# A mixture-of-experts tower: half 1's projections ahead of half 0's last router chunks, the slot table inside half 1's router, and the joint projection in three rounded passes

### Which function is being tuned?

```python
h = silu(patches @ W1 + b1) @ W2 + b2
n = layernorm(h)
scan = exclusive_scan(sigmoid(log_decay), n @ B_w.T @ C_w.T)   # over the 16 patches
h = h + sigmoid(n @ gate_w.T + gate_b) * scan
n = layernorm(h)
probs = softmax(gelu(n @ rW1 + rb1) @ rW2 + rb2)
w, idx = top_k(probs, 2)
for e in range(4):                       # only tokens that chose e count
    out += (gelu(n_e @ We1[e] + be1[e]) @ We2[e] + be2[e]) * w_e
return h + out
```

### What does the change do?

The calls are reordered on every engine. TensorE does projections 4 to 7 and half 1's scan sums before and around router chunks 2 and 3; logits 0 to 3 follow them, and the table matmul stands between router chunks 6 and 7. `wcat` and the transposed rows are split into high and low parts, and the projection is three rounded passes. The low part of expert 2's second matrix is made by negating its high part and adding the matrix from memory with an accumulating DMA. VectorE makes the low parts of experts 1 and 3, GpSimd only that of expert 0. The low part of the first tile is made before the second half's ranking.

```diff
-    PB = (4, 5, 6, 7, 2, 3, 7, 1)
+    PB = (4, 5, 6, 7, 2, 3, 6, 7)
-    RB = (6, 7, 1, 6, 6, 7, 1, 4)
+    RB = (6, 7, 1, 2, 6, 7, 1, 4)
...
@@ GpSimd
+            def w2e_add(part):
+
+                s = slice(4 * part, 4 * part + 4)
+                pool.wait_ge(w2e_negated, part + 1)
+                nc.gpsimd.dma_start(w2e_lo[:, 2, s], we2[2].rearrange("(c p) n -> p c n", p=P)[:, s, :],
+                                    accum_op=ALU.add).then_inc(w2e_summed, 16)
...
-            w2e_low(0, 0)
-            w2e_low(0, 1)
+            w2e_low(0)
+            w2e_low(1)
             inverse_deviation(3)
-            w2e_low(1, 0)
+            w2e_add(0)
+            w2e_add(1)
...
             gather(0)
             gather(1)
-            w2e_low(1, 1)
-            w2e_low(2, 0)
             gather(2)
-            w2e_low(2, 1)
             gather(3)
@@ ScalarE
-                    nc.scalar.activation(hT1[:, k, c, :], bank[T1B[k][c]][:, :], ACT.Copy).then_inc(hT1_ok, 1)
+                    hi_part(hT1_hi[:, k, c, :], bank[T1B[k][c]][:, :], hT1_ok)
...
+            def w2e_negate(part):
+
+                s = slice(4 * part, 4 * part + 4)
+                act.wait_ge(w2e_in[2], 16)
+                hi_part(w2e_hi[:, 2, s], w2e_raw[:, 2, s], w2e_rounded)
+                act.wait_ge(w2e_rounded, part + 1)
+                nc.scalar.activation(w2e_lo[:, 2, s], bf(w2e_hi[:, 2, s]), ACT.Copy, scale=-1.0).then_inc(w2e_negated, 1)
...
             router(0)
+            w1e_high(3, 0)
+            router(1)
+            w1e_high(3, 1)
+            w2e_high(0, 0)
             gates(4)
-            router(1)
-            w1e_high(3, 0)
+            w2e_high(0, 1)
             gates(5)
+            w2e_high(1, 0)
+            gates(6)
+            w2e_high(1, 1)
+            gates(7)
             router(2)
-            w1e_high(3, 1)
+            w2e_negate(0)
             router(3)
-            gates(6)
-            w2e_high(0, 0)
-            gates(7)
-            w2e_high(0, 1)
-            w2e_high(1, 0)
-            w2e_high(1, 1)
+            w2e_negate(1)
             normalise(1)
...
+            xg_high(0, 0)
             table(3, ACT.Exp)
@@ VectorE
             deviation(0)
+            dve.wait_ge(wcat_hi_ok, 1)
+            lo_part(wcat_lo[:, :, :], wcat[:, :, :], wcat_hi[:, :, :], wcat_ok)
+            for c in range(DC):
+                dve.wait_ge(hT1_ok, c + 1)
+                lo_part(hT1_lo[:, 0, c, :], bank[T1B[0][c]][:, :], hT1_hi[:, 0, c, :], hT1_lo_ok)
             x_low(1, 3)
...
             deviation(0)
+            shifts(0)
             embedded(1)
-            shifts(0)
             deviation(1)
             xT_low(0)
+            for c in range(DC):
+                dve.wait_ge(hT1_ok, DC + c + 1)
+                lo_part(hT1_lo[:, 1, c, :], bank[T1B[1][c]][:, :], hT1_hi[:, 1, c, :], hT1_lo_ok)
             project(4)
             project(5)
+            project(6)
+            residual(2)
+            project(7)
...
+            w2e_low(1, 0, 3)
+            residual(3)
+            dve.wait_ge(h2_ok, 4)
+            deviation(1)
+            w2e_low(1, 1, 4)
+            shifts(1)
...
-            project(6)
             choose(0)
             count_up(0, mask_a_ok)
-            residual(2)
-            project(7)
-            residual(3)
-            dve.wait_ge(h2_ok, 4)
-            deviation(1)
             first_positions()
-            shifts(1)
+            xT_low(1)
             first_slots()
-            xT_low(1)
             first_tiles()
...
+            xg_low(0, 0)
             choose(1)
             count_up(1, mask_ok)
-            xg_low(0, 0)
             second_weights()
@@ TensorE
-                    ins = T.matmul(bank[PB[g]][:, :], hT1[:, k, c, rows(g % 4)], wcat[:, c, :], start=c == 0,
-                                   stop=c == DC - 1)
+                    ins = three(bank[PB[g]][:, :], hT1_hi[:, k, c, rows(g % 4)], hT1_lo[:, k, c, rows(g % 4)],
+                                wcat_hi[:, c, :], wcat_lo[:, c, :], c == 0, c == DC - 1)
...
             embed(1, 5)
+            pe.wait_ge(gate_ok, 4)
+            keep_warm(3, 7)
             second_layer(1)
             transpose_xn(0)
             transpose_h(1)
             router(0)
             router(1)
             project(4)
+            project(5)
+            project(6)
+            sum_up(2)
+            project(7)
             router(2)
+            sum_up(3)
+            router(3)
             logits(0)
-            project(5)
-            router(3)
             logits(1)
             logits(2)
-            project(6)
             logits(3)
-            sum_up(2)
-            project(7)
+            keep_warm(5, 6)
             pe.wait_ge(mask_a_ok, 1)
...
-            sum_up(3)
             transpose_xn(1)
+            keep_warm(4, 5)
             router(4)
             router(5)
             logits(4)
             router(6)
             logits(5)
-            router(7)
-            logits(6)
-            keep_warm(8, 3)
-
             for a in range(2 * GH):
                 pe.wait_ge(onehot_a_ok, a // GH + 1)
                 ins = T.matmul(bank[0][:, 0:NAP], ohlo_a[:, a, :], tabrhs_a[:, a, :], start=a == 0, stop=a == 2 * GH - 1)
             ins.then_inc(table_a_done, 1)
+            router(7)
+            logits(6)
             logits(7)
-            keep_warm(8, 3)
+            keep_warm(4, 3)
```

More of the change, by code:

```diff
@@ L73, in tower @@
     wcat = place("wcat", [DC, 2 * D], 128)
+    wcat_hi = place("wcat_hi", [DC, 2 * D], 132, f32r)
+    wcat_lo = place("wcat_lo", [DC, 2 * D], 128, f32r)
+    hT1_lo = place("hT1_lo", [2, DC, HT], 136, f32r)
     powers = place("powers", [DC, SEQ], 207.25)
@@ L113, in tower @@
     gate = place("gate", [G, D], 187.75)
-    hT1 = place("hT1", [2, DC, HT], 195.75)
+    hT1_hi = place("hT1_hi", [2, DC, HT], 195.75, f32r)
     power_cols = place("power_cols", [DC, P], 199.75)
@@ L191, in tower @@
     w1e_hi_ok, w1e_ok = sem("w1e_hi_ok"), sem("w1e_ok")
-    w2e_last_ok, w2e_hi_ok, w2e_ok = sem("w2e_last_ok"), sem("w2e_hi_ok"), sem("w2e_ok")
+    w2e_hi_ok, w2e_pool_ok, w2e_dve_ok = sem("w2e_hi_ok"), sem("w2e_pool_ok"), sem("w2e_dve_ok")
+    w2e_rounded, w2e_negated, w2e_summed = sem("w2e_rounded"), sem("w2e_negated"), sem("w2e_summed")
     embed_done, silu_done = sem("embed_done"), sem("silu_done")
@@ L198, in tower @@
     hT1_done, hT1_ok, decay_ok = sem("hT1_done"), sem("hT1_ok"), sem("decay_ok")
+    hT1_lo_ok, wcat_hi_ok, wcat_ok = sem("hT1_lo_ok"), sem("wcat_hi_ok"), sem("wcat_ok")
     proj_done, weighted_ok, gate_in_ok, gate_ok = sem("proj_done"), sem("weighted_ok"), sem("gate_in_ok"), sem("gate_ok")
@@ L290, in w1e_low, with w2e_low, rw1_low @@
                 ins.then_inc(w1e_ok, 1)
-            def w2e_low(e, part):
-                pool.wait_ge(w2e_hi_ok, 2 * e + part + 1)
+            def w2e_low(part):
+                pool.wait_ge(w2e_hi_ok, part + 1)
                 for hc in range(4 * part, 4 * part + 4):
-                    ins = nc.gpsimd.tensor_tensor(w2e_lo[:, e, hc], w2e_raw[:, e, hc], bf(w2e_hi[:, e, hc]), ALU.subtract)
-                ins.then_inc(w2e_ok, 1)
-            pool.wait_ge(cst_in, 32)
-            inverse_deviation(0)
-            pool.wait_ge(rw1_hi_ok, 1)
-            for c in range(DC):
+                    ins = nc.gpsimd.tensor_tensor(w2e_lo[:, 0, hc], w2e_raw[:, 0, hc], bf(w2e_hi[:, 0, hc]), ALU.subtract)
+                ins.then_inc(w2e_pool_ok, 1)
+            def w2e_add(part):
[3 more added lines that the diff above has]
+                                    accum_op=ALU.add).then_inc(w2e_summed, 16)
+            def rw1_low(c):
+                pool.wait_ge(rw1_hi_ok, 1)
                 for q in range(2):
@@ L304, in _ @@
                     ins = nc.gpsimd.tensor_tensor(rw1_lo[:, c, s], rw1_raw[:, c, s], bf(rw1_hi[:, c, s]), ALU.subtract)
-            ins.then_inc(rw1_ok, 1)
+                ins.then_inc(rw1_ok, 1)
+            pool.wait_ge(cst_in, 32)
+            inverse_deviation(0)
             w1e_low(0, 0)
@@ L308, in _ @@
             w1e_low(1, 0)
+            w1e_low(1, 1)
+            rw1_low(0)
             inverse_deviation(1)
-            w1e_low(1, 1)
-            inverse_deviation(2)
+            rw1_low(1)
             w1e_low(2, 0)
             w1e_low(2, 1)
+            inverse_deviation(2)
             w1e_low(3, 0)
             w1e_low(3, 1)
-            w2e_low(0, 0)
-            w2e_low(0, 1)
+            w2e_low(0)
+            w2e_low(1)
             inverse_deviation(3)
-            w2e_low(1, 0)
+            w2e_add(0)
+            w2e_add(1)
             pool.wait_ge(idx_a_ok, 1)
@@ L445, in _ @@
                                  ACT.Copy).then_inc(merged_ok, 1)
-            for k in range(2, KC):
+            x_high(1, 2)
+            act.wait_ge(gw_ok, 1)
+            act.wait_ge(merged_ok, 1)
+            hi_part(wcat_hi[:, :, :], wcat[:, :, :], wcat_hi_ok)
+            for k in range(3, KC):
```

(89 more changed lines are left out.)

### What did one profiled run look like?

One profiled execution on the slowest core, in us unless ns is written; L12 is line 12 of the kernel. 1 busy time (PEld: TensorE's weight loads), 2 busy tenths in 40 slices (PEclk: granted clock), 3 DMA queues, 4 the chain that ended last, 5 costly groups with the idle time before them and its releaser, 6 DMA issues.

```text
span 245.8 us, 4442 instructions
## 1 busy us (share of the span) xinstructions
PE 215.2 (88%) x1235; PEld 177.3 (72%) x1237; DVE 132.6 (54%) x309; ACT 108.2 (44%) x197; POOL 98.5 (40%) x108
## 2 busy tenths in 40 slices
PE   8999998699917993599999999999999999999920
PEld 3678556567504871487899999999999999999920
DVE  2665765611788029868965554555455455554400
ACT  4693554736256460316134444343444444444400
POOL 0000988465783029810446444433333444222240
PEclk9999999889975899599999999999999999999985
DMA  6999914990094001000004322212222222211121
GB/s 190 323 338 396 411 52 154 355 362 7 8 334 171 0 0 43 24 21 1 24 21 67 64 31 33 35 31 41 43 43 43 43 43 43 21 21 23 23 22 21
DMA packets 15883, 24.13 MB, mean 98 GB/s; under 512 B 1568, under 2 KB 12064, under 8 KB 15744
## 3 DMA queue, kind: packets, MB, share of 16 engines
q1 hardware_dynamic: 12080, 18.99, 22.3%
q0 software_dynamic: 3648, 4.98, 12.8%
q10 hardware_dynamic: 144, 0.01, 0.0%
HBM read 19.26 MB, written 4.72 MB: 98 GB/s over the span
## 4 chain that ended last, share of the span: by engine, by line
PE 74%; DVE 9%; DMA 5%; ACT 4%; POOL 2%; issue 2%; DVEq 1%; SPq 1%; POOLq 0%
PE bank L967 14%; PE bank L968 13%; PE bank L969 13%; PE bank L1210 6%; PE bank L1057 5%; DMA out_rows<-y_w,scatter_idx 3%; PE bank L1022 3%; DVE lg L707 2%; PE bank L987 2%; PE bank L1093 2%; PE bank L988 2%; PE bank L1072 2%; PE bank L982 2%; PE bank L1094 2%; ACT xn L415 2%
## 5 line engine op out<-in xcount | busy, mean ns | idle before, releaser
L361 POOL DMA_INDIRECT out_rows<-y_w,scatter_idx x19 | 30.3, 1592 | 65.4 <-ACT y_w L517 58.8
L967 PE MATMUL bank<-w2e_hi,hT_hi 128*128 x152 | 44.5, 293 | 0.1
L969 PE MATMUL bank<-w2e_hi,hT_lo 128*128 x152 | 43.0, 283 | 0.0
L968 PE MATMUL bank<-w2e_lo,hT_hi 128*128 x152 | 43.0, 283 | 0.0
L895 DVE TENSOR_TENSOR hpre<-bank,be_bc 128x512 f32<-128x512 f32 x38 | 26.1, 691 | 28.8 <-PE bank L969 27.5
L967 PE MATMUL bank<-w1e_hi,xg_hi 128*128 x76 | 31.2, 411 | 6.2 <-DVE xg_lo L558 6.2
L558 DVE TENSOR_TENSOR hT_lo<-hT_raw,hT_hi 128x512 fp32r<-128x512 f32 x38 | 26.1, 692 | 16.4 <-ACT hT_hi L510 16.4
L330 POOL DMA_INDIRECT xg<-xn_rows,gather_idx x19 | 20.0, 1051 | 28.4 <-DVE scatter_idx L771 15.0
L968 PE MATMUL bank<-w1e_lo,xg_hi 128*128 x76 | 30.4, 399 | 0.0
L969 PE MATMUL bank<-w1e_hi,xg_lo 128*128 x76 | 30.2, 397 | 0.0
L967 PEld LDWEIGHTS bank<-w2e_hi,hT_hi 128*128 128x128 f32 x152 | 29.1, 192 | 0.2 <-issue 0.2
(11 more groups left out here) (180 smaller groups left out, 363.8 us busy)
## 6 DMA issues: line engine op xcount, KB each, us to landing
w1e_raw<-in_we SPq DMA_DIRECT2D x4, 1024.0 KB, 12.1
w2e_raw<-in_we SPq DMA_DIRECT2D x4, 1024.0 KB, 9.2
x_raw<-in_xT SPq DMA_DIRECT2D x12, 256.0 KB, 4.9
be_bc<-in_be SPq DMA_DIRECT2D x1, 2048.0 KB, 7.9
out_rows<-h SPq DMA_DIRECT2D x2, 512.0 KB, 6.8
xn_rows<-xn SPq DMA_DIRECT2D x2, 512.0 KB, 5.8
w_raw<-in_w SPq DMA_DIRECT2D x6, 128.0 KB, 4.6
rw_raw<-in_rw SPq DMA_DIRECT2D x1, 512.0 KB, 6.0
```

Source lines behind the costliest of these rows:

```text
L361: nc.gpsimd.indirect_dma_start(out=out[:, :], out_offset=bass.IndirectOffsetOnAxis(ap=scatter_idx[:, j:j + 1], axis=0), in_=y_w[:, j % 2, ...
L967: T.matmul(dst, st_hi, mv_hi, start=first, stop=False)
L968: T.matmul(dst, st_hi, mv_lo, start=False, stop=False)
L969: return T.matmul(dst, st_lo, mv_hi, start=False, stop=last)
```

### How long did it take before?

| | us |
|---|---|
| median of three runs | 249.23 |
| the profiled execution, its own time | 247.59 |
| its span in the profile | 245.8 |
| TensorE busy | 215.2 (88%) |
| VectorE, ScalarE, GpSimd busy | 132.6, 108.2, 98.5 |
| half 1's second embedding layer ends | 43.4 |
| TensorE idle before the transposes of half 0's normalised rows | 1.61 |
| one pass of a plain fp32 128x512 matmul (granted clock at full) | 0.43 |
| one rounded pass of the same shape at the same clock | 0.23 |
| last logits (chunk 7) end | 91.0 |
| first gather: index ready, rows landed | 90.5, 94.7 |
| last expert result written by VectorE begins | 228.6 |

### What did the forecast say?

TensorE was taken as the bound from the first up-projection on, so an earlier start counts in full: 9.4, 1.8 and 7.4 us sum to 18.6, less 1.6 for slips gives 17 us, hence 232 us, range 227.5 to 238.

### What happened to the run time?

Run time went down by 7.8%.

The kernel took 228.96 us (median of four executions, 227.87 to 230.62) beside 248.7 us for the kernel before in the same runs: a ratio of 0.922, 95% interval 0.915 to 0.929, 19.7 us less. The profiled execution took 230.62 us with a span of 228.8 us, 17.0 us under the span of before. That difference is smaller than that of the medians because the profiled execution of before was faster than its median and that of after the slowest of its four. In what follows distances inside the kernel are told from the spans, gains of whole kernels from the medians. Of the run with the plain fp32 projection, further down, two of the four executions (233.29 and 233.52 us) fell in a slower state of the chip and are left out, so that it has no interval.

What follows compares the result with a forecast made beforehand.

Steps and rivals of the forecast that it cites:

- The residual of half 1 comes 9.4 us earlier: First of three steps: half 1's residual, ending at 69.9 us before, put at 60.5 us, 9.4 us gained.
- The reason given: Half 1's four projections sit between router chunks, each followed by a wait for GELU, gate or VectorE.
- The early shift: Half 0's shift, at 44.13 us behind half 1's embedding, comes at about 41, so TensorE meets no 1.6 us hole.
- The rounding of the projections' operands: Ahead of projection 0, rounding costs VectorE some 2.5 us, which the projections' shorter passes give back.
- the three steps: Earlier first up-projection: half 1's residual 9.4 us, router chunk 4 to last logits 1.8, logits to matmul 7.4; sum 18.6.
- The allowance of 1.6 us for slips: Taken off 18.6 us for ranking beside the first tile, ScalarE's extra roundings and negations, and transfers perhaps holding up VectorE's ranking.
- Router chunk 4 to the last logits: Second step: this stretch takes 11.2 us instead of 13.0 without eight filler matmuls, 1.8 us gained.
- The wait between logits and first up-projection: Third step: with GpSimd's subtractions gone and table and ranking reordered, 2.9 of 10.3 us remain, 7.4 us gained.
- The tile stage: First up-projection to last expert result on VectorE, 127.3 us; TensorE-bound, so the change is worth what it moves that start.
- The accumulating transfers could cost over 20 us: Strongest way to a slower kernel: 1 MB transfers hold up VectorE and queued gathers, about 252 us; slower given 0.02.
- the fear: That the accumulating transfers hold up VectorE and the gathers behind them in their queue for over 20 us.
- the first step: Half 1's residual ends 9.4 us earlier, at 60.5 us, through projections side by side, shorter passes and half 0's early shift.

### Why was the prediction right in its total?

The forecast was 232 us, 17 us less, in a range of 227.5 to 238. The kernel took 228.96 us, 19.7 us less by the medians and 17.0 us less by the spans of the profiled executions.

The main cause of the measured outcome is that the first up-projection starts 15.96 us earlier (85.30 instead of 101.26 us), while TensorE is as full behind it as it was (busy 99% of the stretch in both). The experiments give the parts of the 19.7 us so:

- GpSimd's subtractions of the second matrices, taken from behind the gathers, and the end of the router in its new order: 9.65 us together (238.94 us against 248.59). The first alone gives 7.4 us, the second alone 5.4 us.
- half 1's four projections next to each other: 5.6 us. With them alone put back between router chunks the kernel took 235.1 us against 229.48 on the same chip.
- the twelve new filler matmuls, on zeros and of no use to the result: 2.0 to 2.6 us. Without them the kernel took 231.52 us, against 229.48 and 228.96.
- half 0's earlier shift and the three rounded passes: 1.7 us together, measured in a kernel with the old projection order (237.27 against 238.94). With plain fp32 in the projection of the full change it took 229.11 and 229.33 us, so that the passes have no gain of their own that these runs can show.

These add up to 19.0 to 19.6 us. That they come so near the whole is in part chance: two of them were measured by adding to the kernel before and two by taking from the full change, and the kernel with the old projection order had two waits that the full change does not have, 1.0 us more ahead of router chunk 4 and 1.20 us for the gather.

**The residual of half 1 comes 9.4 us earlier.** Right in size: 8.8 us, 69.9 to 61.1. That the place of the projections matters is shown by the kernel with them alone put back between the router chunks, whose residual ends at 67.1 us. The reason given, that each was followed by a wait, was read only in part: in the kernel before TensorE was busy for all of the 17.5 us from 48.7 to 66.2 us. It was VectorE that waited, 3.12 and 4.00 us for projections 5 and 6, while TensorE did chunks and logits. So the order did not save TensorE's time there; it moved router work from ahead of the residual to behind it, where TensorE had stood idle for 6.00 us.

**The early shift, at about 41 us, closes TensorE's hole of 1.6 us.** The hole is closed: the shift came at 42.17 instead of 44.13 us, and the transposes of half 0's normalised rows follow the embedding layer without idle time. But they start at 44.35 instead of 44.98 us, only 0.6 us earlier, since the embedding layer itself began at 40.82 instead of 39.68 us, behind the waits of the next step.

**The rounding of the projections' operands costs VectorE 2.5 us in half 0, which the shorter passes give back.** Wrong. The time of VectorE was right (1.22 us for `wcat` and 1.28 us for the rows), and so were the passes (six of 0.23 us), but TensorE waits 1.40 us for the last low part and 0.75 us for `pt` (the powers of the decay, copied by VectorE) behind it. Half 0's residual ends at 38.5 us, against 37.5 with plain fp32. The step that failed treated a cost on VectorE and a saving on TensorE as if they cancelled: TensorE had to wait for the rounding to end before it could save anything.

**Nothing is lost between the residual and router chunk 4.** This was not said but was in the sum, since the three steps left that stretch of 8.0 us out. It grew to 10.5 us, and it is the largest error: 2.4 us. Three parts of it can be read from the two traces. The normalisation starts 4.7 us behind the residual instead of 3.9: VectorE's new low part of expert 1 runs beside GpSimd's power for the deviations, which took 1.91 us where it took 1.01, and the shift waits 0.90 us for it. From there to the transposes of the normalised rows it is 2.65 us instead of 0.65. They stand behind the matmuls that count half 0's choices in TensorE's program, and these wait for the mask of half 0's ranking, which VectorE now makes behind the shift, at 66.93 us, where before it had made it ahead of half 1's residual. From the transposes to chunk 4 it is 3.1 instead of 3.5 us. By this reading the new place of the ranking cost 2.0 us; no run moved it back. VectorE's line of the mask and TensorE's lines of the counts and the transposes, in the kernel after:

```profile
66.93 0.37 DVE L761 TENSOR_SCALAR mask<-rank 128x16 f32<-128x16 f32 x1
```

```profile
67.58 0.58 PE L1181 MATMUL bank<-incl,cst 128*128 128x4 f32 x2
68.03 0.57 PE L1182 MATMUL bank<-incl,cst 128*128 128x4 f32 x2
68.45 1.95 PE L1082 MATMUL bank<-cst,xn 128*128 128x128 f32 x8
```

The allowance of 1.6 us for slips named the ranking that the transposes wait for, but as something that accumulating transfers might hold up. The transfers took 2.84 us of issue, ended at 68.4 us, long ahead of the gather at 79.95, and delayed no gather here. Whether they stretched the 0.37 us of the mask (0.18 us elsewhere) was not tried. It also named four more roundings on ScalarE ahead of the second normalisation; the program has three (`wcat` and expert 2's matrix in two parts) and two negations, and ScalarE stood idle for 1.69 us ahead of that normalisation, so they delayed nothing there.

**Router chunk 4 to the last logits takes 11.2 us instead of 13.0.** Right: 11.2 us. Without the new fillers it took 12.7 us, and the forecast never counted them: it named only those that were taken away. So the step is right partly by luck. The forecast carried over the clock of the kernel before, where TensorE left the 1.2 GHz level within 3.2 us of chunk 4's start; without the new fillers this took 5.3 us.

**The wait between logits and first up-projection shrinks from 10.3 to 2.9 us.** Right: 2.5 us. The mechanism, VectorE stopped by GpSimd's subtractions, is shown by the kernel before with those subtractions alone moved (to VectorE, to ScalarE and an accumulating transfer): the subtraction of the maximum went from 5.99 to 0.17 us, and the first up-projection started 4.8 us earlier.

**The tile stage keeps its 127.3 us.** Nearly: 126.2 us. TensorE no longer stands idle for 5.32 us ahead of it, and no longer starts it at half the clock.

**The accumulating transfers could cost over 20 us.** They did not; the two landed 6.1 and 9.4 us after their issue, by 76 us, and the first down-projection starts at 97.1 us. On a small scale the fear was sound: in the kernel with only GpSimd's part and the router's new end, the second transfer was issued right ahead of the gather, and TensorE waited 1.39 us for the gathered rows. The full change makes the negations earlier, and that wait is gone.

The total in spans was met only because the misses, -2.4 us ahead of router chunk 4, -0.6 us in the first step and +1.2 and +0.4 us in the last two, together come near the allowance of 1.6 us, which had been set aside for other slips. That is luck.

### What carries over to other kernels?

Where one engine's short chain (here scale, gate, sum, residual) has to be fed by several matmuls, put those matmuls next to each other and let independent ones follow; between them each costs the chain its own length (2.77 and 3.68 us of waiting against 0.5 us). Look for a VectorE instruction that takes many times its usual time and see what GpSimd did beside it: moving that work to idle places gave 7.4 us here, more than the 5.99 us of the instruction. Before moving a chain behind another one, look at what waits for it: half 0's ranking, put behind half 1's shift, held up the transposes for 2.0 us. A cheaper matmul that needs prepared operands gains only where the preparation is done before TensorE arrives.

### What did the runs show of the hardware?

A 128x16 subtraction on VectorE, usually 0.17 us, stood for 5.99 us while GpSimd issued a gather and then ran eight subtractions in a row (0.7 us each), and was back at 0.17 us when these were gone, although a gather was still issued beside it. In the kernel with the end of the router alone changed both sides paid: VectorE's instructions took 0.7 to 0.8 us where 0.17 to 0.29 is usual, GpSimd's eight 7.64 us where 5.47 is. This fits the Trainium skill, page "SBUF — State Buffer", section "Who interferes with whom", by which the two engines share ports under an exclusive lock; all the VectorE instructions named here read two operands from SBUF. The same page, section "SBUF: two separate sides", says that the lock is held for one instruction, which fits the waits of 0.7 us, the length of one GpSimd instruction. The 5.99 us are longer than one such instruction by far: the subtraction began 0.5 us ahead of the eight and outlasted them, and here the measurement decides. Why the same neighbours stop one instruction for all of their time in one kernel and many for a short time each in another stays open.

Twelve fillers of no use to the result were worth 2.0 to 2.6 us at the end: the granted clock from 71.5 to 84 us was 0.92 with them and 0.81 without, although router chunk 4 started 0.6 us earlier without.
